# The first batch's attention values made before their gate, with keys projected first, other banks for W2's transposes, and new instruction orders

**Profile.** The page is one execution under the profiler, slowest core; times in us unless marked ns, Lnnn a source line. Parts: engine busy times, 40 slices in busy tenths (PEclk is TensorE's granted clock), DMA queues, the critical chain, the costliest instruction groups (busy, mean ns, idle before and its releaser), DMA issues.

```text
span 234.2 us, 5060 instructions; the slowest of 8 cores (229.0 to 234.2 us)
## 1 busy us (share of the span) xinstructions
PE 225.1 (96%) x1679; PEld 181.4 (77%) x1679; DVE 186.8 (80%) x484; ACT 158.5 (68%) x384; POOL 145.3 (62%) x213
## 2 busy tenths in 40 slices
PE   8999999998998999999999999799999999999994
PEld 8998888765885887779777786568888888888882
DVE  0487599998676999869476868898889979898894
ACT  2003792799887799976997999747566675656560
POOL 4155333599988854752500515697997995999960
PEclk9999999999999999999999999999999999999999
DMA  6999999664659745000200006863000200020103
GB/s 189 242 296 307 373 344 283 194 227 140 229 199 290 252 152 208 3 1 4 92 0 4 0 6 44 246 142 110 0 3 1 90 0 0 3 90 0 45 4 134
DMA packets 7489, 28.96 MB, mean 124 GB/s; under 512 B 976, under 2 KB 1064, under 8 KB 5544
## 3 DMA queue, kind: packets, MB, share of 16 engines
q1 hardware_dynamic: 7464, 28.64, 39.6%
HBM read 26.51 MB, written 2.13 MB: 122 GB/s over the span
## 4 chain that ended last, share of the span: by engine, by line
PE 61%; DMA 15%; DVE 11%; POOL 4%; ACT 3%; issue 2%; SPq 2%; DVEq 0%; POOLq 0%
DMA w_T_sb<-w_T 8%; PE ps L758 5%; PE ps L761 5%; PE ps L737 5%; PE ps L759 5%; PE ps L740 4%; PE ps L738 4%; PE ps L797 3%; DMA ring<-x_pos 3%; PE ps L791 3%; PE ps L792 3%; DMA w_buf<-route_rows 3%; PE ps L853 3%; PE ps L818 3%; PE ps L816 3%; PE ps L815 3%
## 5 line engine op out<-in xcount | busy, mean ns | idle before, releaser
L711 POOL TENSOR_TENSOR h<-h,w_buf 128x512 f32<-128x512 f32 x36 | 49.3, 1393 | 8.6 <-ACT w_buf L1115 8.6
L1149 DVE BATCH_NORM_STATS2 bn<-ring 128x6 f32<-128x256 f32 x128 | 44.0, 413 | 12.8 <-DMA ring<-x_pos 12.8
L1074 ACT ACTIVATE h_hi<-ps 128x512 fp32r<-128x512 f32 x46 | 27.3, 597 | 14.2 <-PE ps L761 7.8
L1295 DVE SCALAR_TENSOR_TENSOR h_lo<-ps,h_hi 128x512 fp32r<-128x512 f32 x46 | 31.1, 682 | 6.8 <-ACT h_hi L1074 6.7
L704 POOL TENSOR_TENSOR h_lo<-h_raw,h_hi 128x512 fp32r<-128x512 f32 x18 | 23.0, 1287 | 13.1 <-ACT h_hi L1072 13.1
L715 POOL TENSOR_TENSOR stored_lo<-h,stored_hi 128x512 fp32r<-128x512 f32 x18 | 25.3, 1409 | 9.0 <-ACT stored_hi L1091 9.0
L966 PE MATMUL ps<-zeros 128*128 128x128 f32 x204 | 28.3, 298 | 1.1 <-POOL zeros L649 1.1
L966 PEld LDWEIGHTS ps<-zeros 128*128 128x128 f32 x204 | 26.5, 210 | 1.9 <-POOL zeros L649 1.1
L758 PE MATMUL ps<-h_hi,w_hi 128*128 128x512 f32 x64 | 27.4, 429 | 0.2
L737 PE MATMUL ps<-xn_hi,w_hi 128*128 128x512 f32 x64 | 26.6, 415 | 0.9 <-DVE h_lo L1295 0.7
L1084 ACT ACTIVATE h<-ps,prm 128x512 f32<-128x512 f32 x36 | 24.4, 685 | 3.9 <-PE ps L761 3.6
(11 more groups left out here) (155 smaller groups left out, 481.8 us busy)
## 6 DMA issues: line engine op xcount, KB each, us to landing
ring<-x_pos SPq DMA_DIRECT2D x15, 1024.0 KB, 7.6
w_buf<-route_rows SPq DMA_DIRECT2D x12, 256.0 KB, 10.4
x<-x_chan SPq DMA_DIRECT2D x4, 512.0 KB, 10.9
x_own<-x_own_in SPq DMA_DIRECT2D x4, 512.0 KB, 11.6
out<-x SPq DMA_DIRECT2D x8, 256.0 KB, 2.0
ring<-x_pos SPq DMA_DIRECT2D x2, 512.0 KB, 15.4
w_T_sb<-w_T SPq DMA_DIRECT2D x2, 512.0 KB, 15.9
wqk_sb<-wqk_T SPq DMA_DIRECT2D x1, 512.0 KB, 18.0
```

The lines of the kernel that those rows point to most:

```text
L711: pool.tensor_tensor(h2[a][:], h2[a][:], w_buf[:, e, columns(j)], ALU.mult).then_inc(stored_weighed, 1)
L1074: act.activation(h1_hi[:, b % 2], z, ACT.Relu).then_inc(h1_hi_ready, 1)
L1149: op = dve.bn_stats(bn6[:, n % BN_SLOTS, h], chunk_view(k)[:, h].rearrange("p c j -> p (c j)"))
L1295: dve.scalar_tensor_tensor(h1_lo[:, b % 2], ps[:, bank1(b)], 0.0, h1_hi[:, b % 2].bitcast(F32), ALU.max, ALU.subtract).then_inc(h1_lo_read ...
```

**Timings so far.**

| what | value |
| --- | --- |
| median of 3 runs | 235.28 us (235.04 to 236.15) |
| the profiled execution, its time | 236.02 us |
| its span on the slowest core | 234.2 us (cores 229.0 to 234.2) |
| PE busy in the span | 225.1 us (96%) |
| DVE busy | 186.8 us (80%) |
| ACT (ScalarE) busy | 158.5 us (68%) |
| POOL (GpSimd) busy | 145.3 us (62%) |
| `busy` matmuls of zeros on PE (L966) | 204 instructions, 28.3 us |
| DMA | 28.96 MB, mean 124 GB/s |

**Task.**

```python
def conv(x, Wq, bq, Wk, W1, W2):          # x is _ln_c(input)
    xm = jnp.mean(xp, axis=3)             # xp: (B, C, F, T)
    q, k = xm @ Wq.T + bq, xm @ Wk.T
    w = softmax(einsum('bhcd,bhed->bhce', qh, kh))     # 8 heads
    y = einsum('bhce,bhed->bhcd', w, vh)  # reshaped to (B, C, T, F)
    s = jnp.mean(y, axis=(2, 3))
    s = jax.nn.relu(s @ W1.T)
    s = jax.nn.sigmoid(s @ W2.T)          # the gate, one value for each channel
    return y * s[:, :, None, None]
def ffn(x, ...):                          # 8 experts, x is _ln_t(tokens)
    w = softmax(mean(x, axis=0) @ Wr + br)
    h = relu(bn(x @ W1[e] + b1)); h = relu(bn(h @ W2[e] + b2))
    return sum_e (h @ Wo[e] + bo) * w[e]
x = x + conv(_ln_c(x)); t = tokens(x); t = t + ffn(_ln_t(t))
```

**Change tried.** For batch 0, `attn_plain` normalizes the first head's probabilities as soon as the first exponential is there. They are transposed (into bank 0) and multiplied into `values` without the gate. ScalarE multiplies the eight value tiles by the reciprocal deviation (`value_scale`). The gate, a column, is turned into a row in all partitions by one matmul (`gate_row`, bank 7). In `x1`, VectorE multiplies 512 columns by that row into PSUM and then adds the input, in two instructions in place of four for each half. Batches 1 to 3 keep the gated matrix. For all batches the keys are projected ahead of the queries; in batch 0 the projections start on the first half of the centred sums, and `scores` is cut in two. W2's transposes go to banks 3 and 4, so the first `layer1` units wait for W1's low parts in place of W2's. Small operands (`se1`, the routing rows) are padded to 128 or 96 rows. The orders of all engines are laid anew.

```diff
 PLAN (numbers are places in the engine's order; first entries)
-    "sum": (50, 61, 71, 72, 73, 115, 126, ...),
-    "weights_T": (85, 89, 91, 113),
-    "values": (111, 112, 161, 162, ...),
-    "xn_T": (121, 130, ...),
-    "layer1": (124, 125, 127, ...),
+    "sum": (53, 67, 78, 79, 80, 120, 128, 142, ...),
+    "weights_T": (93, 98, 119, 121),
+    "values": (114, 115, 116, 117, 174, 175, ...),
+    "gate_row": (118,),
+    "xn_T": (130, 139, ...),
+    "layer1": (133, 134, 135, ...),
-    "stats": (..., 21, 22, 23, 27, 35, 36, 37, 39, 45, ...),
-    "top": (24, 25, ...),  "low_weights": (26, 31, 33, 42),
-    "gate": (34, ...),  "x1": (38, 41, ...),  "xn_low": (43, 58, ...),
+    "stats": (..., 21, 22, 25, 26, 35, 36, 37, 38, 40, 47, ...),
+    "top": (23, 24, ...),  "attn_plain": (28,),  "low_weights": (31, 33, 45, 46),
+    "gate": (34, ...),  "x1": (39, 42, ...),  "xn_low": (43, 60, ...),
-    "exp": (11, 12, ...),  "high_weights": (10, 13, 14, 18),
+    "exp": (12, 13, ...),  "high_weights": (14, 16, 22, 23),  "value_scale": (19, 20),
@@ weights_bank
-            return ps[:, (1, 7)[j]]
+            return ps[:, ((1, 7), (3, 4))[n][j]]
@@ layer1
-                        pe.wait_ge(w_lo_ready, HALVES * W2 + u + 1)
+                        pe.wait_ge(w_lo_ready, u + 1)
+                        if u == 1:
+                            pe.wait_ge(x1_pos_ready, HALVES)
@@ tensor
+                    if s == "gate_row":
+                        pe.wait_ge(gate_ready, 1)
+                        pe.wait_ge(w_lo_ready, HALVES)
+                        pe.matmul(gate_row_ps, gate[:, 1:2].to_broadcast([P, P]), ident, start=True, stop=True).then_inc(gate_row_full, 1)
@@ scalar
+                    if s == "value_scale":
+                        act.wait_ge(values_full, b + 1)
+                        for i in range(b * TQ // 2, (b + 1) * TQ // 2):
+                            op = act.activation(x1_pos[:, i], tile(i), ACT.Copy, scale=rstd[:, 0, i // PAIR, 0, i % PAIR].unsqueeze(1))
+                        op.then_inc(values_scaled, 1)
@@ vector
+                    if s == "attn_plain":
+                        dve.wait_ge(exped, 1)
+                        link(dve.reciprocal(inv_total[:, 0:1], total[:, 0:1]))
                         dve.tensor_scalar(attn[:], probs[:, 0], inv_total[:, 0:1], 1.0 / C, ALU.mult,
                                           ALU.subtract).then_inc(probs_centred, 1)
@@ x1
+                        if b == 0:
+                            part = slice(half * TQ // 2, (half + 1) * TQ // 2)
+                            gated = tok_ps[:, half].rearrange("p (i c) -> p i c", c=C)
+                            dve.wait_ge(values_scaled, half + 1)
+                            dve.wait_ge(gate_row_full, 1)
+                            dve.tensor_tensor(gated, x1_pos[:, part], gate_row_ps.unsqueeze(1).to_broadcast([P, TQ // 2, C]),
+                                              ALU.mult).then_inc(x1_gated, 1)
+                            dve.wait_ge(x1_gated, half + 1)
+                            op = dve.tensor_tensor(x1_pos[:, part], gated, x_own[:, b % 2, part], ALU.add)
-                        for i in range(half * TQ // 2, (half + 1) * TQ // 2):
+                        for i in range(half * TQ // 2, (half + 1) * TQ // 2) if b else ():
```

More of the change, by code:

```diff
@@ L55 @@
 BO_ROWS = (GROUPS - 1) * HD + E
+ROUTE_ROWS = GROUPS * HD
 LOW_HIGH, HIGH_LOW = slice(HD, HD + E), slice(2 * HD, 2 * HD + E)
 SPREAD = 4
+PROJ = 1 + FH
 ADDED = ((0, 0), (2, 0), (0, 1), (2, 1), (1, 0), (3, 0), (1, 1), (3, 1))
+VALUES = tuple((b, i, i + n) for b in range(B) for n in ((TQ // 4) if b == 0 else (TQ // 2),) for i in range(0, TQ, n))
 ON_VECTOR = (PIECES_OF[CPB - 1] - 2, PIECES_OF[CPB - 1] - 1)
@@ L113 @@
-    "stats": (0, 1, 2, 3, 4, 5, 6, 7, 8, 9, 10, 11, 12, 13, 14, 15, 21, 22, 23, 27, 35, 36, 37, 39, 45, 46, 47, 48,
-        49, 50, 51, 52, 53, 54, 55, 56, 57, 59, 60, 61, 63, 65, 66, 68, 69, 72, 73, 78, 80, 81, 82, 83, 88, 89, 91,
-        92, 93, 95, 96, 98, 100, 101, 103, 109),
[3 rows of a table added]
+    "sum": (53, 67, 78, 79, 80, 120, 128, 142, 148, 158, 159, 168, 180, 184, 201, 202, 211),
+    "wr_mean": (77,),
+    "proj": (85, 86, 87, 151, 152, 153, 183, 185, 186, 222, 223, 224),
+    "scores": (89, 90, 155, 156, 192, 193, 231, 232),
@@ new lines @@
+    "key_rows": (91, 157, 203, 237),
+    "weights_T": (93, 98, 119, 121),
+    "attn_T": (107, 169, 212, 247),
+    "values": (114, 115, 116, 117, 174, 175, 214, 215, 249, 250),
+    "se1": (111, 163, 208, 242),
+    "se2": (113, 165, 210, 244),
+    "gate_row": (118,),
+    "x1_T": (123, 131, 179, 181, 218, 220, 254, 255),
+    "xn_T": (130, 139, 187, 189, 228, 229, 263, 264),
[6 rows of a table added]
+    "logits": (136, 194, 233, 257),
+    "logits_T": (141, 197, 235, 259),
+    "route_T": (265,),
+    "route_parts": (266, 268),
@@ new lines @@
+    "spread": (271, 272, 276, 278),
+    "layer3_stored": (282, 283, 289, 291, 297, 298, 311, 312, 315, 316, 318, 319, 326, 327, 333, 335, 336, 343, 344,
+        349, 353, 354, 355, 363, 365, 366, 368, 370, 377, 378, 383, 384, 386, 391, 392, 393),
+    "layer3": (None,) * 36 + (284, 290, 294, 299, 300, 303, 306, 307, 323, 324, 328, 334, 341, 342, 348, 350, 358,
+        359, 364, 367, 374, 375, 376, 385, 387, 389, 394, 395),
+    "stats": (0, 1, 2, 3, 4, 5, 6, 7, 8, 9, 10, 11, 12, 13, 14, 15, 21, 22, 25, 26, 35, 36, 37, 38, 40, 47, 48, 49,
+        50, 51, 52, 53, 54, 55, 57, 58, 59, 61, 62, 63, 65, 66, 68, 69, 72, 77, 78, 80, 81, 82, 83, 84, 85, 86, 93,
+        94, 96, 97, 99, 100, 101, 102, 107, 108),
@@ L116 @@
     "newton": (16, 17),
-    "centre": (19, 62, 90, 116),
     "wr_centre": (18,),
[L119 to L128, removed]
@@ L129 @@
-    "logits_add": (64, 105, 127, 144),
[4 rows of a table removed]
[L134 to L142, removed]
@@ L172 @@
-    "high2": (None,) * 36 + (162, 164, 169, 170, 173, 177, 180, 182, 185, 187, 192, 193, 199, 203, 205, 211, 212, 214,
-        215, 222, 226, 231, 235, 238, 242, 243, 248, 249),
-    "pick": (0, 1, 2, None, None, 7, 9, 13, 16, 19, 21, 23, 26, 29, 33, 35, 36),
+    "centre": (19, 64, 90, 116),
+    "k_copy": (20, 67, 92, 122),
+    "top": (23, 24, 70, 71, 104, 105, 126, 127),
+    "attn_plain": (28,),
+    "gate_sum": (27, 29, 73, 74, 111, 112, 131, 132),
+    "se_in": (30, 75, 113, 133),
+    "se_relu": (32, 76, 114, 135),
@@ new lines @@
+    "low_weights": (31, 33, 45, 46),
+    "gate": (34, 79, 115, 137),
+    "x1": (39, 42, 88, 89, 118, 119, 140, 141),
+    "norm_t": (41, 44, 91, 120, 143),
+    "xn_low": (43, 60, 98, 109, 124, 125, 150, 154),
+    "logits_add": (56, 106, 128, 145),
[4 rows of a table added]
+    "route_shift": (146,),
+    "route_share": (147,),
+    "route_low": (151, 152),
+    "low_bo": (156,),
+    "weigh": (None,) * 36 + (158, 160, 165, 167, 172, 173, 179, 180, 186, 189, 193, 199, 201, 207, 208, 214, 216, 223,
+        226, 230, 232, 237, 242, 243, 250, 252, 260, 261),
@@ new lines @@
+    "stored_low_odd": (159, 166, 174, 185, 190, 192, 200, 206, 213, 219, 222, 229, 238, 239, 244, 249, 256, 259),
+    "low2": (None,) * 36 + (161, 164, 169, 170, 176, 177, 181, 182, 188, 191, 197, 204, 205, 211, 212, 217, 218, 225,
+        227, 233, 236, 240, 245, 246, 251, 257, 262, 263),
+    "add_experts": (196, 198, 224, 234, 253, 254, 264, 265),
+    "root": (1, 2, 3, 4, 6, 17, 21, 34, 40, 44, 45, 54, 66, 69, 78, 85, 95),
+    "prm_root": (5,),
+    "w1_sum": (7,),
+    "q_copy": (8, 9, 49, 50, 81, 82, 113, 114),
@@ new lines @@
+    "scale_weights": (10, 11),
+    "exp": (12, 13, 53, 55, 90, 94, 121, 124),
+    "attn_T_copy": (15, 64, 101, 133),
+    "high_weights": (14, 16, 22, 23),
+    "value_scale": (19, 20),
+    "se_exp": (18, 59, 100, 129),
+    "root_t": (24, 28, 72, 108, 142),
+    "x1_copy": (25, 29, 73, 75, 106, 109, 140, 141),
+    "xn_rest": (26, 32, 77, 111, 145),
+    "column": (0,),
+    "xn_copy": (27, 39, 79, 86, 115, 116, 151, 156),
[5 rows of a table added]
+    "logits_copy": (33, 87, 120, 144),
+    "high_wo": (135,),
+    "route_exp": (147,),
@@ new lines @@
+    "route_copy": (152,),
+    "route_high": (153, 155),
+    "high_bo": (128,),
+    "spread_copy": (158, 159, 166, 167),
+    "stored_high": (162, 165, 172, 173, 178, 179, 180, 185, 186, 193, 195, 196, 198, 202, 203, 205, 208, 211, 213,
+        215, 220, 222, 223, 227, 228, 234, 235, 236, 237, 240, 241, 245, 246, 248, 252, 253),
+    "high2": (None,) * 36 + (168, 171, 175, 176, 183, 184, 187, 188, 192, 194, 200, 206, 207, 212, 214, 217, 218, 224,
+        225, 230, 231, 238, 239, 242, 247, 250, 254, 255),
@@ L175 @@
+    "pick": (0, 1, 2, None, None, 7, 8, 13, 16, 18, 20, 23, 28, 29, 32, 34, 36),
     "params": (3,),
@@ L177 @@
     "scale_second": (5, 6),
-    "xn_first": (8, 10, 30, 39, 42),
-    "low1_pool": (11, 12, 14, 15, 17, 18, 20, 22, 24, 25, 27, 28, 31, 32, 34, 37, 38, 40),
+    "xn_first": (9, 10, 30, 39, 42),
```

(137 more changed lines are left out.)

61 lines of the change are left out of this document (14 added, 47 removed), and 36 rows, old and new, of the table PLAN.

**Forecast.** TensorE was taken to bound the kernel from its first layer unit on. An earlier start (0.5 us) and a moved sum (1.13 us), together 1.6 us, less 0.5 us for new waits: 235.28 - 1.1 = 234.2 us, range 232.4 to 236.2 us.

**After the run.** New time over old: 1.0049, so close to no change.

The changed kernel took 237.02 us (median of 19 runs) where the kernel before, measured beside it, took 235.97 us: a ratio of 1.0049, with a 95% interval of 1.0029 to 1.0069. It is slower by about 1.1 us. On a second chip the same pair came to 1.0065 (1.0041 to 1.0088). Times in us are medians over all executions; ratios and intervals leave out those in which a die ran slow.

A forecast was written before the change was run, and what follows sets the result against it.

The forecast's parts named there:

- the first unit would start earlier: Start of the first layer unit, at 44.94 us before: claimed to come some 0.5 us earlier.
- the first one: Ahead of the first layer unit: TensorE runs only filler between the steps of batch 0's chain; no size of its own.
- the x1 path breaks even: Batch 0, gate to x1: 1.0 us more statistics and x1, against a gate 0.6 us earlier and 0.3 us multiply saved.
- W2's low part, gone from in front of the tokens' low part: Right ahead of the first layer unit: removing this 0.68 us instruction was to shorten the start by some 0.5 us.
- a chunk's sum, moved in front of the first unit: TensorE: a whole chunk's sum, 1.13 us, moved from 46.70 us to over filler ahead of the first units, as gain.
- The strongest way to slower: Longer first x1 and eight scalings delay first unit 1 us, new orders stall TensorE 1.2 us: 237 us; slower chance 0.16.

**Why the prediction was wrong.**

I forecast 234.2 us, between 232.4 and 236.2 us, and a gain of 1.1 us; measured were 237.02 us and a loss of 1.1 us against the kernel before at 235.97 us. The main cause of the loss is filler. The new order of TensorE executes seven more 128x128 matmuls of zeros ahead of batch 0's first three sums (75 in place of 68, 0.24 to 0.28 us each), although the input of a sum lies ready (the second chunk's for 3.0 us). With those seven left out and nothing else changed, the kernel took 235.00 us where the changed one took 236.28 us and the kernel before 234.85 us, all on one chip: 1.28 us of a loss of 1.43 us. With seven added to the kernel before at the same places, it took 236.55 us against 235.00 us. The lower granted clock of one die (0.985 to 0.989) in the first profile is not the cause: on the second chip that die's clock was 0.998 and the loss 1.43 us.

**That the first unit would start earlier.** I forecast 234.2 us, from a start of the first layer unit brought forward by 0.5 us. It moved back by 1.5 us (median over the cores 44.5 to 46.0 us). The step that failed is the first one: I called the matmuls of zeros something that TensorE runs between the steps of the chain (the rows that I cited for it show none), and looked at the path only from the gate on. On an engine with one fixed order they aren't gap filling once they outlast the gap: they are the critical path. The counts stood in the two orders (first sum at place 50 before, at place 53 after, with a filler at every place ahead of it).

**That the x1 path breaks even.** I set a gate 0.6 us earlier and a saved multiply of 0.3 us against 0.7 us of statistics and 0.3 us of x1. From `centre` to the gate's reciprocal the time fell from 12.01 to 11.47 us on core 0, from the reciprocal to x1 it rose from 2.52 to 2.71 us, and from x1 to the normalized tokens from 3.39 to 3.79 us. So it did break even, within 0.1 us. With the gate put back into the matrix and filler in the gap, the kernel took 236.66 us against 235.00 us, and 0.8 us more from the gate's reciprocal to the first unit. That is no price of the gate's place by itself: the input of the second normalization's root was ready equally soon in both forms (4.94 and 4.92 us after the reciprocal began), and the wait of 0.95 us behind it comes from ScalarE's order, which was laid for the ungated form.

**That W2's low part, gone from in front of the tokens' low part, shortens the start by 0.5 us.** It gave nothing (an operand is split into a rounded high part and the low part that is left of it; a unit's matmuls take both). Before, on core 0, that instruction ran from 43.76 to 44.43 us, while ScalarE wrote the tokens' high part from 43.75 to 44.35 us, and the tokens' low part began at 44.38 us: it stood in a wait that was there anyway. In both kernels the low part begins 0.63 us after the high part does.

**That a chunk's sum, moved in front of the first unit, is worth 1.1 us.** No gain shows. In the kernel without the seven matmuls of zeros, with the sum put back behind the first two units, the time was 235.43 us, against 235.51 us with it in front. I took TensorE for full from its first unit on, by its busy time at 170 to 200 us. Between 40 and 60 us it was 1.1 us short of full before the change (cores 0 and 2) and 1.9 to 2.5 us after it (cores 0, 3 and 5), waiting for pick tiles among others, so the sum had room there. Something was gained behind the first unit all the same: from its start to the end the quickest core took 184.1 us in the changed kernel and 185.5 us in the kernel before. With the sum put back it was 184.3 us, so that gain isn't the sum's; no run isolates it. An average far behind a stretch says nothing about the stretch.

**The strongest way to slower** that I named was a longer first x1 with eight scalings, and new stalls. My own terms for it add up to 235.28 + 1 + 1.2 = 237.5 us, not 237 us. It wasn't the one: on core 0 the chain from `centre` to the first unit is 0.05 us longer, while `centre` itself starts 1.59 us later.

What stays open: without the seven matmuls of zeros the changed kernel is 1.0017 (0.9986 to 1.0049) and, on the other chip, 1.0025 (1.0002 to 1.0049) of the kernel before. The rest of the change gains or loses at most a little. It does help the quick cores: on the second chip the core with the shortest span took 229.2 us before and 228.2 us with the change but without the seven matmuls of zeros, the core with the longest span 233.1 and 232.9 us (medians of the executions). On some cores the statistics ahead of x1 wait for their chunk (up to 2.3 us, x1 at 40.63 us in place of about 38 us), and in two traces of that kernel TensorE, idle meanwhile, was then granted a clock of about 0.6 for 4 us. That these waits are what holds the slowest cores back is seen in the traces; no run took them away.

**What to carry to other kernels.**

Filler that keeps an engine's clock up is real work in a fixed order. Count it in front of each instruction that matters and compare the time at which that instruction's input was ready with the time at which it started: no idle time before it is the warning, not the all-clear. Here already the kernel before has a sum waiting, with its pick tile ready at 12.05 us and its start at 14.94 us on core 0; no run took filler away there.

Too little filler isn't free either: when a step moves in the order, the filler around it has to move along, or the matmuls behind the gap may run at the lower clock, as they did here on five cores of eight. And read the busy time of the very stretch into which work is moved.

**What the runs showed of the hardware that I had not expected.**

With the gate back in the matrix and no filler in the gap, TensorE of core 3 was idle for 1.06 us of two (0.94 us busy from 34 to 36 us). Its clock was granted at 0.57 over the next 4 us, near the lower of its two levels, and at 1.00 again from 40 us on; sixteen records of 128 columns took 3.53 us in place of 2.03 us. The same gaps don't always do it: core 5 of that execution was busy for 0.67 us from 34 to 36 us, and its clock stayed at 1.00 over the next 4 us.

The changed kernel's first profiled execution shows another, smaller drop, on die 0 alone. Core 0, in two stretches:

```profile
152.00:160.00 8.00, 8.00 (x32) 6.65 (x31) 6.35 (x10) 4.80 (x9) 8.00 (x7) 0.81 0.46 96
168.00:180.00 12.00, 12.00 (x53) 9.72 (x52) 11.29 (x17) 7.47 (x14) 9.23 (x8) 1.00 0.12 46
```

TensorE was busy all through, and the matmuls of 512 columns took 0.43 us each in the slower stretch in place of 0.39 us; core 4 shows 1.00 in the same 8 us. By the Trainium skill, "TensorE: Matmul & The Clock Gate", section "Seeing it yourself", a peak-current limit takes a whole die to 13/16 of the clock, 81.2%, once several of its cores run dense matmuls, and holds it while the load lasts. The trace agrees with the figure (0.81) and with the die; from 80 to 90 us all four of its cores are at 0.91 to 0.92 on average, but from 150 to 164 us only cores 0 and 1 are lower (0.84) and cores 2 and 3 show 1.00, so there it isn't the whole die. Nor is it held: core 0 was back at 1.00 from 168 to 180 us with TensorE busy all through. On the second chip the same kernel hardly shows it (0.991 to 1.000) and loses no less, so it isn't what made the change slower. What brings it, the chip or the moment, no run shows.
